# Softmax weights scaled on GpSimd, scores in four row groups, and a new order of work around them, in a decoder layer on eight cores

## What was changed

The multiplication of the exponentials by the reciprocals of their sums goes from VectorE to GpSimd, at the same precision and in the same place of memory. Before, each group of four heads' scores was one matmul over 128 rows against keys spread out with zeros, which GpSimd wrote first (`heads_apart`); after, each head is a matmul of its own over its 32 rows, four row groups side by side, into four banks, and the spread-out keys are gone. The first half of the output projection moves from chunk 6 to chunk 7; in chunks 5 and 6 the outputs are turned after the state matmuls; the orders of the second sequence's first projections, of the maxima, sums and exponentials in the last chunk, and of several loads change too.

```diff
@@ sync
-        LATE_BEHIND = {2: late_loads[1:3], 3: late_loads[0:1], 4: late_loads[3:5], 5: late_loads[5:8]}
+        last_loads = [(xwo[:], a["xwo"]), (fb2[:], a["fb2"].partition_broadcast(P))]
+        LATE_BEHIND = {2: late_loads[1:2], 3: late_loads[2:4], 4: late_loads[0:1], 5: late_loads[4:6]}
...
-            for n in (PARTS, PARTS + 1):
-                load_weights(BATCHES - 1, n)
             sp.wait_ge(s["silu_a"], 4 * CH * BATCHES)
...
                 sp.dma_start(then, there).then_inc(s["refilled"], 16)
+            for n in (PARTS, PARTS + 1):
+                load_weights(BATCHES - 1, n)
@@ orders of the projections' banks
         def place(n, q):
-            return (q + 2) % BANKS if n < 2 else q
+            return (q + 2) % BANKS if n < NHH else q
@@ gpsimd
-                    if c == CH - 2 and not more:
-                        heads_apart(0)
...
+            def normalized(b, t):
+                own = tails[b]
+                pool.wait_ge(s["rinv_v"], 2 * b + t + 1)
+                pool.tensor_tensor(own["ex"][:, half(t), :], own["ex"][:, half(t), :], own["r_1"][:, half(t)].unsqueeze(2).to_broadcast([P, XH, SK]), ALU.mult).then_inc(s["exn_p"], 1)
...
             def both_tails(b, c):
-                heads_apart(c)
                 tail_out(c)
+                normalized(b, 0)
+                normalized(b, 1)
                 norm_root(b, 1)
+                normalized(c, 0)
+                normalized(c, 1)
                 norm_root(c, 1)
@@ scalar, last chunk
                     if back:
                         vn_out(0)
+                    if last and not more:
+                        exponentials(0, 0)
                     if state:
                         scaled_outputs()
                     if last and not more:
                         scores_out(0, 1)
+                        squared(0, 0)
...
-                    if last and not more:
-                        exponentials(0, 0)
@@ scalar
             def scores_out(b, t):
                 own = tails[b]
-                for q in range(XG * t, XG * t + XG):
-                    act.wait_ge(s["sc_ps"], 8 * b + q + 1)
-                    A(own["qk_sum"][:, XG * q:XG * q + XG, :].rearrange("p r k -> p (r k)"), own["bank"][q % 4][:, 0:XG * (SK + 1)], ACT.Copy).then_inc(s["qk_a"], 1)
+                by_group = own["qk_sum"][:, half(t), :].rearrange("p (g j) k -> p j g k", j=XG)
+                for j in range(XG):
+                    act.wait_ge(s["sc_ps"], 8 * b + XG * t + j + 1)
+                    A(by_group[:, j], own["bank"][j][:, 0:XG * (SK + 1)].rearrange("p (g k) -> p g k", k=SK + 1), ACT.Copy).then_inc(s["qk_a"], 1)
@@ tensor, last chunk
+                    if last and more:
+                        project_out(b, 0)
+                        outputs()
+                        part(b + 1, 0, banks=(2,))
+                        outputs_turned()
+                        part(b + 1, 0, banks=(3,))
+                        project_out(b, 1, more)
                     if last and not more:
                         scores(0, 0)
-                    if last:
+                        project_out(b, 0)
                         outputs()
-                        if more:
-                            part(b + 1, 0, banks=(2, 3))
-                        if not more:
-                            scores(0, 1)
+                        scores(0, 1)
                         outputs_turned()
-                        project_out(b, 1, more)
+                        project_out(b, 1)
...
-                    if state and not last:
+                    if state and c < CH - SLOTS:
                         outputs_turned()
                     if back:
                         from_state(0)
                         from_state(1)
+                    if CH - SLOTS <= c < CH - 1:
+                        outputs_turned()
                     if c == CH - 2:
                         keys_and_values()
-                        project_out(b, 0)
@@ tensor
             def scores(b, t):
...
+                if t == 1:
+                    pe.wait_ge(s["qk_a"], 8 * b + XG)
                 for g in range(XG):
-                    if t == 1:
-                        pe.wait_ge(s["qk_a"], 8 * b + g + 1)
-                    MM(own["bank"][g][:, 0:XG * (SK + 1)], own["qTx"][:, g, P * t:P * t + P],
-                       own["keys_apart"][:, XG * g:XG * g + XG, :].rearrange("p r k -> p (r k)"), start=True, stop=True).then_inc(s["sc_ps"], 1)
+                    for j in range(XG):
+                        r = slice(32 * j, 32 * j + 32)
+                        ins = MM(own["bank"][j][:, (SK + 1) * g:(SK + 1) * (g + 1)], own["qTx"][r, g, P * t:P * t + P], own["kTx"][r, g, :], start=True, stop=True)
+                        if g == XG - 1:
+                            ins.then_inc(s["sc_ps"], 1)
...
             def between(b):
-                part(b + 1, 0, mid=lambda: tail_x1(b), banks=(0, 1))
+                part(b + 1, 0, banks=(0, 1))
+                tail_x1(b)
+                part(b + 1, 1, banks=(2,))
                 tail_queries(b)
-                part(b + 1, 1)
+                part(b + 1, 1, banks=(3, 0, 1))
                 decay_sums(b + 1)
@@ vector, last chunk
+                    if last and not more:
+                        maxima(0, 0)
                     if front:
                         power_turned(2)
...
                     if last and not more:
-                        maxima(0, 0)
+                        sums_of(0, 0)
@@ vector
             def normalized(b, t):
...
-                v.wait_ge(s["rinv_v"], 2 * b + t + 1)
-                v.tensor_tensor(own["ex"][:, half(t), :], own["ex"][:, half(t), :], own["r_1"][:, half(t)].unsqueeze(2).to_broadcast([P, XH, SK]), ALU.mult).then_inc(s["exn_v"], 1)
...
             def both_tails(b, c):
                 tail_out(c)
-                sums_of(b, 0)
                 sums_of(b, 1)
```

More of the change, by code:

```diff
@@ L237, in build @@
         kTx, = lay([(XG, SK + 1)], at)
-        keys_apart, = lay([(XG * XG, SK + 1)], [r_and_v, 0])
         vx, = lay([(D + DK,)], at, SK)
@@ L244, in build @@
             bank=[bank[i] for i in (0, 6, 7, 5)], exT=turned_views(desk[:, EXT:], x_both), rnd=rnd, x1b=x1b, qTx=qTx, aoT=qTx,
-            kTx=kTx, keys_apart=keys_apart, vx=vx, x2=x2, x2T=x2T, x2b=x2b, yln=yln, x3=x3, **softmax_views(desk), **small_views([sb("small", [P, 5 * ROWS + 4 * XH + 10 * TT]), 0]))
+            kTx=kTx, vx=vx, x2=x2, x2T=x2T, x2b=x2b, yln=yln, x3=x3, **softmax_views(desk), **small_views([sb("small", [P, 5 * ROWS + 4 * XH + 10 * TT]), 0]))
         co_flat = co[:].rearrange("p i t -> p (i t)")
@@ L251, in build @@
         kept_vx, = lay([(D + DK,)], at, SK)
-        kept_apart, = lay([(XG * XG, SK + 1)], list(at))
         kept_x2, kept_x2T, kept_x2b, kept_yln = lay([(TT, D), (KC, T), (TT, D), (TT, D)], at)
@@ L256, in build @@
             bank=bank[1:5], exT=turned_views(co_flat[:, EXT:], wide), rnd=kept_rnd, x1b=kept_rows, qTx=kept_qTx, aoT=kept_qTx,
-            kTx=kept_kTx, keys_apart=kept_apart, vx=kept_vx, x2=kept_x2, x2T=kept_x2T, x2b=kept_x2b, yln=kept_yln, x3=kept_x3,
+            kTx=kept_kTx, vx=kept_vx, x2=kept_x2, x2T=kept_x2T, x2b=kept_x2b, yln=kept_yln, x3=kept_x3,
             **softmax_views(co_flat), **small_views(at))
@@ L263, in build @@
         kept = [nc.dram_tensor(f"kept{i}", list(u.shape), F32, kind="Internal").ap() for i, (u, _) in enumerate(keep)]
-        names = """first small fourfold const late pad_v x_in res_in ctx_in w_quarter0 w_quarter1 w_quarter2 w_quarter3 w_in0 w_in1 setup_p setup_a setup_v
+        names = """first small fourfold const late last_in pad_v x_in res_in ctx_in w_quarter0 w_quarter1 w_quarter2 w_quarter3 w_in0 w_in1 setup_p setup_a setup_v
             ab_ps zdec_v eb_a gate_v gpack_v beta_v gtab_p ident_p eseg_ps gsum_a beta_s_a eseg_a
@@ L272, in build @@
             ao_ps yln_v bst_v mv_v ve_v rs_l_p x1_v x1b_p x1T_ps x1T_a ctxT_ps ctxT_a kx_ps kx_a vx_ps vx_v
-            qx_ps qx_a apart_p sc_ps qk_a stat_v d_v e1_a esq_a s1_v s2_v r1_v var_v h1_ps h1_a h2_ps h2_a h3_ps
-            lt_v it_a it_v d2_v e2_a se_v rinv_v eT_ps eT_a av_ps exn_v aoT_a x2_ps x2_v x2b_p
+            qx_ps qx_a sc_ps qk_a stat_v d_v e1_a esq_a s1_v s2_v r1_v var_v h1_ps h1_a h2_ps h2_a h3_ps
+            lt_v it_a it_v d2_v e2_a se_v rinv_v exn_p eT_ps eT_a av_ps aoT_a x2_ps x2_v x2b_p
             x2T_ps x2T_a hid_ps hid_a turn_a rnd_v sin_a q_v act_v x3_ps x3_v stored spilled refilled""".split()
@@ L281, in build @@
         late_loads = [
-            (w_o[:], a["w_o"]), (xwk[:], a["xwk"]), (xwv[:], a["xwv"]), (xwq[:], a["xwq"]), (xwo[:], a["xwo"]),
+            (w_o[:], a["w_o"]), (xwk[:], a["xwk"]), (xwv[:], a["xwv"]), (xwq[:], a["xwq"]),
             (xbv[:], a["xbv"].partition_broadcast(P)), (xbo[:], a["xbo"].partition_broadcast(P)),
-            (fb2[:], a["fb2"].partition_broadcast(P)),
         ]
```

(53 more changed lines are left out.)

## The program it belongs to

```python
x = layernorm(x + delta_rule(x))          # 16 x 256 x 256, 8 heads of 128, short convolutions
x = layernorm(x + cross_attention(x, ctx))  # ctx 16 x 77 x 256, 16 heads of 16
x = layernorm(x + ffn(x))                 # 256 -> 1024 -> 256

# cross_attention
qk = einsum('bhqd,bhkd->bhqk', Q, K)
scores = qk / sqrt(dk)
probs = softmax(scores)
feats = stack([scores.mean((-2, -1)), scores.max(-1).mean(-1), var(probs, ddof=1).mean(-1)])
t = exp(clip(net(feats), log(0.1), log(10)))      # 3 -> 64 -> 64 -> 1, gelu
attn = softmax(qk / (2 * t))
out = linear(einsum('bhqk,bhkd->bhqd', attn, V))

# ffn
hidden = x @ W1 + b1
q = hidden + phase * w_imag * sin(theta + 0.1 * hidden) * 0.1
out = relu(q) @ W2 + b2
```

## The kernel as it stood

| what | value |
|---|---|
| median of 3 runs | 539.92 us (539.38 to 575.47) |
| the profiled execution | 540.57 us, span 538.7 us on core 3, the slowest |
| cores' spans | 529.4 to 538.7 us, mean granted clock 0.970 to 0.983 |
| busy share of the span | TensorE 90%, weight loads 77%, VectorE 75%, ScalarE 65%, GpSimd 50% |
| 215 to 255 us (between the sequences) | TensorE 34.5 of 40 us, VectorE 22.6, ScalarE 19.6, GpSimd 11.7 |
| 255 to 310 us | TensorE 52.6 of 55 us, VectorE 46.3, ScalarE 42.3, GpSimd 39.3 |
| 464 to 485 us (in part 2) | TensorE 15.7 of 21 us, VectorE 20.6, ScalarE 16.6, GpSimd 0 |
| 485 to 508 us (in part 2) | TensorE 20.1 of 23 us, VectorE 18.7, ScalarE 19.0, GpSimd 0.7 |

### Profiler output for the unedited kernel

One profiled execution on the slowest core, in us unless ns is written; L12 is line 12 of the kernel. 1 busy time (PEld: TensorE's weight loads), 2 busy tenths in 40 slices (PEclk: granted clock), 3 DMA queues, 4 the chain that ended last, 5 costly groups with the idle time before them and its releaser, 6 DMA issues.

```text
span 538.7 us, 20065 instructions; the slowest of 8 cores (529.4 to 538.7 us)
## 1 busy us (share of the span) xinstructions
PE 486.8 (90%) x8402; PEld 416.6 (77%) x8402; DVE 404.2 (75%) x1161; ACT 350.8 (65%) x956; POOL 269.1 (50%) x305
## 2 busy tenths in 40 slices
PE   9898798999999998888999989999998997768895
PEld 8687677888888887766878778898887876557773
DVE  2989686788877865375899687788887629798775
ACT  3867575587766666436788667577876536776741
POOL 1726698467677611052369965776664415000020
PEclk9999898899999989988999999899999999898999
DMA  7568503000000020014452000000002400000000
GB/s 215 200 238 144 154 11 102 4 2 5 4 4 3 4 82 9 1 45 129 158 158 79 2 4 4 4 4 4 4 4 100 138 0 2 0 1 0 1 21 20
DMA packets 7337, 27.82 MB, mean 52 GB/s; under 512 B 764, under 2 KB 3024, under 8 KB 4944
## 3 DMA queue, kind: packets, MB, share of 16 engines
q1 hardware_dynamic: 7056, 26.43, 16.3%
q10 hardware_dynamic: 192, 0.12, 0.1%
HBM read 24.99 MB, written 1.55 MB: 49 GB/s over the span
## 4 chain that ended last, share of the span: by engine, by line
PE 61%; DVE 17%; ACT 10%; issue 7%; POOL 2%; DMA 1%; SPq 0%; POOLq 0%; DVEq 0%; ACTq 0%
PE bank L1213 10%; DVE co L1890 7%; PE bank L1453 6%; PE bank L1401 6%; PE bank L1311 5%; PE bank L1410 5%; PE bank L1344 5%; PE bank L1435 3%; PE bank L1259 3%; PE bank L1445 2%; PE bank L1423 2%; PE bank L1354 2%; ACT state_all L739 2%; PE bank L1294 2%; PE bank L1391 1%
## 5 line engine op out<-in xcount | busy, mean ns | idle before, releaser
L1213 PE MATMUL bank<-xT,w_part 128*128 128x256 f32 x512 | 121.3, 393 | 9.5 <-DVE co L1890 6.2
L1213 PEld LDWEIGHTS bank<-xT,w_part 128*128 128x128 f32 x512 | 98.4, 196 | 26.7 <-issue 11.8
L1890 DVE SCALAR_TENSOR_TENSOR co<-bank,first_table,co 128x253 f32<-128x253 f32 (+2 forms) x252 | 100.3, 474 | 21.9 <-ACT co L726 21.9
L726 ACT ACTIVATE co<-bank,first_table 128x256 f32<-128x256 f32 x112 | 46.1, 487 | 30.2 <-PE bank L1213 30.2
L821 ACT ACTIVATE desk<-bank 96x256 f16<-96x256 f32 x64 | 24.0, 375 | 50.9 <-PE bank L1344 50.9
L1959 DVE STREAM_TRANSPOSE desk<-desk 96x256 f16<-96x256 f16 x64 | 28.2, 440 | 28.6 <-ACT desk L821 28.5
L441 POOL TENSOR_TENSOR state_all<-state_all 128x512 f32<-128x512 f32 x14 | 17.8, 1270 | 56.7 <-ACT state_all L739 56.7
L522 POOL TENSOR_TENSOR r_and_v<-space,ones 32x256 f32<-32x256 f32 x48 | 34.5, 720 | 13.7 <-PE bank L1401 9.0
L1344 PE MATMUL bank<-desk 32*32 32x64 f16 (+1 forms) x1920 | 33.2, 185 | 6.2 <-DVE desk L1967 3.2
L1937 DVE SCALAR_TENSOR_TENSOR state_all<-bank,e_in,r_and_v 128x128 f32<-128x128 f32 x128 | 35.2, 337 | 3.4 <-PE bank L1453 3.2
L534 POOL TENSOR_TENSOR rstd<-rs_in,minus_half 128x2 f32<-128x2 f32 x16 | 11.2, 700 | 52.9 <-DVE rs_in L2000 52.9
(11 more groups left out here) (311 smaller groups left out, 1254.1 us busy)
## 6 DMA issues: line engine op xcount, KB each, us to landing
w_part<-in_w_parts SPq DMA_DIRECT2D x17, 1024.0 KB, 6.2
w_part<-in_w_parts SPq DMA_DIRECT2D x4, 256.0 KB, 6.5
w_o<-in_w_o SPq DMA_DIRECT2D x1, 1024.0 KB, 7.2
xT<-in_xT SPq DMA_DIRECT2D x2, 256.0 KB, 4.7
xwk<-in_xwk SPq DMA_DIRECT2D x1, 512.0 KB, 5.8
xwq<-in_xwq SPq DMA_DIRECT2D x1, 512.0 KB, 5.9
xwo<-in_xwo SPq DMA_DIRECT2D x1, 512.0 KB, 6.7
x_tok<-in_x SPq DMA_DIRECT2D x2, 256.0 KB, 9.6
```

The source lines that it names most:

```text
L726: ins = A(co[:, i, :], src[:, j, :], ACT.Copy, scale=conv_w[:, i, CONV - 1:CONV])
L1213: ins = MM(bank[proj_bank(b, n, q)][:, T * j:T * j + T], w_bank[e][:, q, k, DH * j:DH * j + DH], xT[:, k, :], start=(k == 0), stop=(k == K ...
L1890: v.scalar_tensor_tensor(o, src[:, j, 0:T - late_by], conv_w[:, tile, k:k + 1], o, ALU.mult, ALU.add).then_inc(s["tap_v"], 1)
```

## Measured

New time over old: 0.9938, so faster.

The changed kernel takes 538.56 us as the median of 21 runs, and the kernel before, on the same chips, 542.96 us. The ratio is 0.9938, with a 95% interval of 0.991 to 0.9967: faster by 0.6%, 3.4 us of 540. Runs in which the cores of a die were held at a lower clock raise both medians and are left out of all ratios; for three of the experiments too few others remain for a ratio, and those are judged by their stretches.

A forecast was written before the change was run, and what follows sets the result against it. Part 1 was taken as bound by the matmul engine, the tail by VectorE from 464 to 485 us. 539.9 less 2.5 for part 1 and 1.2 for the tail gave 536.2 us, range 531.5 to 540.

The forecast's parts named there:

- the tail: Work at the end, VectorE the limit from 464 to 485 us: lighter VectorE and earlier first output sums give 1.2 us.
- the order of the second sequence's projections between the two sequences: Between the sequences: one more projection bank fills TensorE's 2.4 us layer norm wait; all part 1 changes together give 2.5 us.
- The doubt that evictions limit the next projections: Part 1: evictions on ScalarE and VectorE limit the next projections anyway, so 0.5 us is taken off the 3 us gain.
- The first half of the output projection behind y: Between the sequences: moving this half behind y removes TensorE's 0.6 us wait for the keys, within part 1's 2.5 us.
- The state matmuls ahead of the turning of the outputs: Steps 5 and 6 of part 1: this order removes a 0.8 us wait for the scaled outputs, within the 2.5 us.
- The first output sums come perhaps 0.5 us earlier: Tail: the first output sums come perhaps 0.5 us earlier, counted within the tail's 1.2 us.
- The exponentials start where they did: Tail: the second sequence's exponentials on ScalarE start unchanged, behind turned weights that wait for GpSimd and all four evictions.
- 0.5 to 1 us: Tail: gain from what VectorE no longer queues behind the second sequence's exponentials, as two 1.44 us multiplies leave it.
- The strongest way to slower: Rival: GpSimd multiplies stretch to 3.5 us, exponentials start 2 to 3 us late, stalls only move: 542 us; no separate chance.

## Review

### Why the prediction was wrong, though its number came close

The forecast was 536.2 us from 539.9, a ratio of 0.9931: 2.5 us less between the two sequences, and 1.2 less in the tail, the attention and feed-forward work at the end. Measured were a ratio of 0.9938 (0.991 to 0.9967) and 538.56 us, 2.4 above the forecast. That the ratio came close is luck, as errors cancel: between the sequences 4.5 us were gained in place of 2.5, a step that was counted as a gain lost time in the chunks, and the tail has the wrong sign. The step that failed outright is the tail: 1.2 us less were forecast, and the runs showed 1.8 us more, from a lower clock of TensorE that no term held and from a later start of the second sequence's exponentials.

**The main cause of the gain: the order of the second sequence's projections between the two sequences. Right in kind, and too small.** The forecast said that one more bank of projection ahead of the turning of x1 (the first layer norm's result) fills a 2.4 us wait, and gave all orders of part 1 together 2.5 us. Measured as the mean of eight cores, the stretch from the turning of the first sequence's x1 to the second's decay segments fell from 19.49 to 14.14 us. The bank fills 1.7 us: with these orders alone put back TensorE waits 3.4 us for x1, and with them 1.7. Two things in the stretch were not in the sum. TensorE no longer waits 1.7 us in it for evictions by VectorE, though behind it such a wait grew from 1.0 to 2.4 us. And the 4.0 us at half clock (1.2 GHz in place of 2.4) that it held before are gone: among the cores before, the one with 2.2 us at half clock took 18.65 us here and the one with 6.7 us took 20.66, 0.45 us for each, so an estimate gives the clock 1.8 of the 5.35 us. With these orders alone put back, the stretch was 20.73 us and the kernel's mean span went from 532.6 to 537.0 us, above the 534.2 of the kernel before. The doubt that evictions limit the next projections was right: 1.7 us came back behind the stretch. Net, these orders are worth 5.0 us, of which by the same estimate about 2.3 are clock.

**The first half of the output projection behind y, a product with the state in the last chunk. Right.** The forecast gave it 0.6 us of waiting for the keys, and that wait is gone. In the first sequence the step from chunk 6's output root (GpSimd's one small operation on each chunk's outputs) to chunk 7's fell from 16.24 to 14.82 us (median over the cores), and it was 14.65 us with the turning of chunks 5 and 6 put back. That is 1.4 us, more than the wait for the keys. A second wait of TensorE, ahead of the last chunk's outputs (L1423) for ScalarE's evictions of y, is gone too, as the projection now stands there; before:

```profile
PE bank L1423 <- ACT state_all L826: 0.7, 1, 0.7
```

No run put this half alone back.

**The state matmuls ahead of the turning of the outputs: wrong.** The forecast counted the 0.8 us wait of the turning for the scaled outputs as a gain. That wait is gone, but the forecast only saw TensorE. VectorE works in order, and its gated outputs, which need the turned ones, stand ahead of its operations for the next chunk. The changed kernel's timeline, core 6 (start, duration, engine, line, with the idle time before it in brackets):

```profile
413.54 0.38 PE L1458 MATMUL bank<-later_table,On 128*128 128x128 f32 x2
413.96 0.48 DVE L2017 SCALAR_TENSOR_TENSOR desk<-bank,later_table,desk 128x256 f32<-128x256 f32 x1 [2.25 <-PE bank L1458]
...
414.72 1.08 DVE L1948 SCALAR_TENSOR_TENSOR state_all<-bank,e_in,r_and_v 128x128 f32<-128x128 f32 x4
415.85 1.16 PE L1399 MATMUL bank<-state_all,r_and_v 128*128 128x128 f32 x8 [0.58 <-DVE state_all L1948]
```

VectorE waits 2.25 us for the later turning (L1458), its next work (L1948) is late, and y (L1399) waits for that. Chunk 5 to 6 takes 1.0 us longer in each sequence (14.4 us for 13.4), and with the old order alone put back it is 13.4 us again. The second sequence's chunks lost 2.0 us as a whole, 126.44 for 124.44; the other half goes with 2.1 us more at half clock in them. On the cores that kept the full clock in the chunks they took 123.4 to 124.3 us before, 124.6 to 126.0 after, and 122.8 to 123.9 with the old order of the turning.

**The tail: wrong in sign, the step that failed.** The forecast was 1.2 us less; from the second sequence's keys to the end it became 109.2 us in place of 107.4. Three parts of the reasoning failed.

"The first output sums come perhaps 0.5 us earlier" looked at TensorE and left out what the diff puts ahead of the scaled outputs: the first sequence's exponentials on ScalarE with their table load (1.23 and 1.28 us), and their sum on VectorE (1.44 us). TensorE waits 2.74 and 0.91 us there, where before it was 0.56 (for the keys) and 1.29. The stretch from the keys to the turning of x1 went from 22.74 to 24.35 us; with the exponentials and the sum put back behind, it was 21.41 us.

The clock was in no term. In that stretch TensorE ran at 1.2 GHz for 6.4 us where it had stayed at 2.4 before, after the wait just told, and a projection of 3.72 us took 5.4. Six spare matmuls in the wait kept it at 2.4 GHz, with the projection at 3.72 us and the stretch at 21.99 us, though nothing else came sooner: 2.4 us of the loss are clock. With the clock so held the stretch is even 0.75 us shorter than the 22.74 before, as the scores of the row groups take 1.1 us twice in place of 2.3 and 2.4. So with the clock held about as much came as was forecast here. The Trainium skill ("TensorE: Matmul & The Clock Gate", Part 1) says that the low clock is the engine's default and activity releases it. The trace agrees, 3.72 us with the wait filled and 5.41 without.

"The exponentials start where they did" and "0.5 to 1 us" from the multiplies that leave VectorE: the exponentials of the second sequence started 14.6 to 15.9 us after the first sequence's last network layer, and before at 13.6 on every core. Between the last network layers of the two sequences' temperatures it became 25.29 us in place of 24.35. GpSimd's multiplies are innocent: 2.2 us each, as estimated, and with them back on VectorE the stretch was 25.31 us. The four row groups of the scores cost it. The forecast had named the cause, that the second half of the scores starts only after all four evictions, and gave it no price. With the old scores, and the multiplies still on GpSimd, the stretch was 23.64 us: 1.65 us for the row groups, 0.7 to 1.0 of it the later start of the scores' second half (7.25 us after that layer in place of 6.28 to 6.56). The rest goes with the clock (12.8 us at half speed with them, 7.1 without), which is not shown by itself. And 23.64 us are 0.7 us below the kernel before, which is what the forecast had expected of the lighter VectorE. So the multiplies on GpSimd seem to pay 0.7 us with the old scores, which no run isolates, and they pay nothing beside the row groups.

**The strongest way to slower: half of it came.** The forecast's rival was 542 us, with multiplies stretched to 3.5 us on GpSimd, exponentials 2 to 3 us late and stalls between the sequences that only move to the evictions. The exponentials did start 1.0 to 2.3 us late, but not by GpSimd, whose multiplies took 2.2 us. The stalls between the sequences moved to the evictions in part, but did not only move.

What stays open: how much of a gain in the tail would reach the end. With the exponentials put back 2.9 us were gained, and the last stretch was 1.9 us longer, with 3.3 us more at half speed there. It was as long, within 0.4 us, with only the old order of the turning put back, which leaves the tail as changed, so that the two belong together isn't shown; how the clock could be held there wasn't tried.

### What to carry to other kernels

A wait that ends sooner on one engine counts only if the engines behind it, in their fixed orders, don't stand behind something else; before moving an operation, read what follows it on every engine that reads its result. Splitting a matmul into row groups that fill several banks side by side makes all banks ready at once, so that the next step's pipelining bank by bank is lost; price that against the shorter matmul, here 0.7 to 1.0 us of later start. A wait of TensorE can cost twice, in itself (1.8 us here) and in the clock of the work behind it (2.4 us), and cheap spare matmuls bought the second part back in that stretch; that the whole kernel gains by them isn't shown.

### What the runs showed of the hardware

Beside GpSimd's multiply, VectorE's subtraction with two operands in SBUF took 2.92 us, and 1.44 once GpSimd was done; the reduction with one operand took 1.38 us beside it and 1.42 alone. It was so in the kernel with the old scores too. The Trainium skill ("GPSIMD Engine Reference", Key points) says that GpSimd shares its SBUF interfaces with VectorE and contends with instructions that have two SBUF inputs. The trace agrees, 2.92 against 1.44 us. So of the 2.9 us of multiplies that left VectorE ahead of the second sequence's exponentials, 1.5 us came back as a longer subtraction.

The 32 instructions of the row groups' scores took 1.13 us at the full clock and 2.01 at the lower one; the eight of the old form took 2.37 and 3.9. The row groups are the shorter matmul, and between the last network layers of the two temperatures still the slower stage, 25.29 us against 23.64.
